# Identity matmuls, bias additions and orders of small steps at the join of two attention layers

**Profiler page.** How to read it: one execution, slowest core, us unless ns; L and a number is a source line. 1 busy time by engine, 2 the same in 40 slices (tenths; PEclk the granted TensorE clock), 3 DMA queues, 4 the chain that set the end, 5 groups by cost and what they waited for, 6 DMA issues and landing times.

```text
span 386.5 us, 8353 instructions; the slowest of 8 cores (383.1 to 386.5 us)
## 1 busy us (share of the span) xinstructions
PE 359.0 (93%) x2872; PEld 204.3 (53%) x2872; DVE 262.9 (68%) x732; ACT 280.6 (73%) x638; POOL 208.2 (54%) x313
## 2 busy tenths in 40 slices
PE   7979999999999999997887799999999899999995
PEld 7546666565676667665453142333334226666663
DVE  4787665576676766662789678878887415666666
ACT  1679999998987998998556466776775766556562
POOL 5588889888996673995731637010000004655551
PEclk9999999999999999999999899999999999999999
DMA  5646555543443433330000000000000000000000
GB/s 134 201 106 148 135 136 138 125 98 105 101 108 92 107 79 70 83 81 3 0 2 0 2 0 2 1 0 2 3 0 2 1 2 0 3 2 28 2 2 27
DMA packets 15257, 20.56 MB, mean 53 GB/s; under 512 B 2800, under 2 KB 9200, under 8 KB 15216
## 3 DMA queue, kind: packets, MB, share of 16 engines
q1 hardware_dynamic: 15072, 19.78, 21.3%
q10 hardware_dynamic: 144, 0.26, 0.2%
HBM read 7.71 MB, written 0.52 MB: 21 GB/s over the span
## 4 chain that ended last, share of the span: by engine, by line
PE 71%; DVE 14%; ACT 11%; issue 3%; POOL 1%; DVEq 0%; ACTq 0%; POOLq 0%
PE psum L1126 12%; PE psum L864 9%; PE psum L852 7%; PE psum L1677 7%; PE psum L1651 6%; PE psum L1137 5%; DVE at_neg_max L1865 5%; PE psum L1664 5%; PE psum L836 5%; PE psum L802 3%; ACT at_probT L954 3%; ACT at_prob L943 3%; PE psum L816 2%; DVE psum L1027 2%; PE psum L168 2%
## 5 line engine op out<-in xcount | busy, mean ns | idle before, releaser
L1865 DVE TENSOR_REDUCE at_neg_max<-psum 128x1 f32<-128x512 f32 x128 | 83.5, 685 | 18.9 <-PE psum L1651 18.6
L1041 POOL TENSOR_SCALAR at_prob<-at_prob,at_inv_total 128x128 f32<-128x128 f32 (+3 forms) x128 | 65.7, 531 | 32.9 <-DVE at_inv_total L1034 32.9
L1816 ACT ACTIVATE at_probT<-psum 128x1024 f32<-128x1024 f32 x64 | 62.6, 1022 | 25.7 <-PE psum L1664 25.5
L1027 DVE CUSTOM_DVE_ANT_0 psum<-psum,causal 128x512 f32<-128x512 f32 (+3 forms) x128 | 59.0, 523 | 31.2 <-PE psum L836 31.2
L943 ACT ACTIVATE at_prob<-psum,at_neg_max 128x512 f32<-128x512 f32 (+3 forms) x128 | 67.0, 550 | 11.2 <-DVE at_neg_max L1027 11.2
L1193 POOL TENSOR_TENSOR hidden_lo<-product,hidden_hi 128x512 f16<-128x512 f32 x33 | 37.6, 1158 | 39.1 <-ACT hidden_hi L1182 38.8
L1651 PE MATMUL psum<-keys,qT 128*128 128x512 f16 x128 | 45.3, 387 | 7.4 <-DVE at_neg_max L1865 6.5
L954 ACT ACTIVATE at_probT<-psum 128x512 f32<-128x512 f32 (+3 forms) x128 | 45.7, 454 | 1.1 <-PE psum L852 0.6
L852 PE MATMUL psum<-ident,at_prob 128*128 128x128 f32 x320 | 41.3, 276 | 2.8 <-POOL at_prob L1041 2.8
L1664 PE MATMUL psum<-at_qmT,keys 128*128 128x512 f16 x128 | 38.4, 385 | 4.4 <-ACT at_qmT L1783 2.8
L836 PE MATMUL psum<-at_key,at_query 128*128 128x128 f16 (+7 forms) x256 | 40.9, 299 | 0.3 <-ACT at_prob L943 0.2
(11 more groups left out here) (244 smaller groups left out, 786.4 us busy)
## 6 DMA issues: line engine op xcount, KB each, us to landing
at_key<-at_halves SPq DMA_DIRECT2D x60, 128.0 KB, 2.4
at_query<-at_halves SPq DMA_DIRECT2D x60, 64.0 KB, 2.0
loaded_moe<-in_moe SPq DMA_DIRECT2D x4, 512.0 KB, 4.4
loaded_moe_down<-in_moe_down SPq DMA_DIRECT2D x2, 512.0 KB, 4.2
keys<-in_keys SPq DMA_DIRECT2D x4, 256.0 KB, 3.2
loaded_qk<-in_qk SPq DMA_DIRECT2D x3, 256.0 KB, 9.5
loaded_v<-in_v SPq DMA_DIRECT2D x1, 512.0 KB, 3.7
loaded_w<-in_w SPq DMA_DIRECT2D x1, 512.0 KB, 9.4
```

The source lines that it names most:

```text
L1027: op = dve.tensor_tensor_reduce(out=self.place[i], in0=self.place[i], in1=mask, scale=-1.0, scalar=-MASKED, op0=ALU.add, op1=ALU.min, accu ...
L1041: op = pool.tensor_scalar(prob, prob, self.inv_total[j][:, i:i + 1], 1.0, ALU.mult, ALU.mult)
L1816: act.activation(self.probT[group % 2][:, s, 2 * half:2 * half + 2, :].rearrange("p k t -> p (k t)"), self.s_bank[half], ACT.Exp, scale=RO ...
L1865: dve.tensor_reduce(self.neg_max[group % 2][:, t, s:s + 1], self.max_bank[n % 2], AX_X, ALU.max, negate=True).then_inc(self.max_done, 1)
```

**Starting point.**

- median of 3 runs: 389.58 us (389.31 to 389.7)
- profiled execution: 388.47 us
- its span, slowest core (core 3): 386.5 us, granted clock 0.996
- core 2: 385.6 us, granted clock 0.994
- the other six cores: 383.1 to 384.1 us, granted clock 0.997 to 1.000
- TensorE matmul busy: 359.0 us (93%)
- VectorE, ScalarE, GpSimd busy: 262.9, 280.6, 208.2 us
- chain that ended last: TensorE 71%, VectorE 14%, ScalarE 11%, issue 3%, GpSimd 1%

**Reference program.**

```python
xn = layernorm(x)
x = x + attention(xn, Q, K, V, W) + gated_ffn(xn, w_gate, w_up, w_down)   # 16 heads of 64, causal softmax
xn = layernorm(x)
x = x + rotary_attention(xn, Wq, Wv, Wo, bo) + mixture(xn, router_w, ...)  # 16 heads of 8, keys of position only; 8 experts
# rotary_attention ends with: out @ Wo.T + bo
```

**Patch.** The last head's products move from GpSimd to VectorE, and in every unit the second head's reciprocals come ahead of the low half of the unit before. The last FFN product and the last low half come ahead of the seventh row maxima. The bias is added per sequence: for the first in two pieces beside the first attention, for the second behind the rotation and copies of that sequence's queries, where it was one addition over both right behind the second layer norm. The steps of the norm's statistics come one after each maxima instead of two. In slots 2 and 3 of group 0, six matmuls of the bf16 identity with itself stand at three places each, behind a wait for the FFN's sum, into the bank of y, which nobody reads before it is started anew.

```diff
--- before.py
+++ after.py
@@ -275,9 +275,9 @@
             ffn.vector_multiply(dve, 0, 0)
             at1.vector_maxima(dve, range(4, 6))
             ffn.vector_multiply(dve, 0, 1)
+            ffn.vector_multiply(dve, 0, 2)
+            at0.y_low(dve, at0.last)
             at1.vector_maxima(dve, range(6, at1.AHEAD))
-            at0.y_low(dve, at0.last)
-            ffn.vector_multiply(dve, 0, 2)
             at1.vector(dve)
 
             at1.take_sums(dve, "after", at1.LAST - 1)
@@ -303,7 +303,8 @@
             pool.wait_ge(norm0.lo_done, 1)
             w.split(pool, 0, 2)
             for g in range(2 * UNITS):
-                at0.normalise(pool, g)
+                if g < 2 * UNITS - 1:
+                    at0.normalise(pool, g)
                 gpsimd_behind(pool, c, g)
             for k in range(NHID):
                 ffn.gpsimd_gate(pool, 0, k)
@@ -375,8 +376,12 @@
         norm1.normalise(pool, 0, range(0, 3))
     elif g == 23:
         norm1.normalise(pool, 0, range(3, NB))
+    elif g == 24:
+        w.wait_constants(pool)
+        at1.add_bias(pool, 0, range(0, 2))
+    elif g == 25:
+        at1.add_bias(pool, 0, range(2, NB))
     elif g == 26:
-        w.wait_constants(pool)
         pool.wait_ge(at1.cleared, 2)
         pool.wait_ge(beside.queries_taken, 1)
         at1.turn_parts(pool, 0, H, at1.rotating, 0)
@@ -761,6 +766,7 @@
             sem, ("hi_done", "exp_done", "pT_copied", "val_copied", "y_hi_done"))
         self.max_done, self.lo_done, self.sums_inverted, self.prob_ready, self.y_lo_done, self.z_added = map(
             sem, ("max_done", "lo_done", "sums_inverted", "prob_ready", "y_lo_done", "z_added"))
+        self.last_prob_ready = sem("last_prob_ready")
         self.first_ready, self.first_hi, self.first_lo = map(sem, ("first_ready", "first_hi", "first_lo"))
         self.moved = [sem(f"moved{j}") for j in range(2)]
 
@@ -840,7 +846,10 @@
     def turn(self, pe, unit, j, k):
         g = 2 * unit.number + j
         bank, keys = self.pT_bank[k], self.TURNS[k]
-        pe.wait_ge(self.prob_ready, g + 1)
+        if g == 2 * UNITS - 1:
+            pe.wait_ge(self.last_prob_ready, 1)
+        else:
+            pe.wait_ge(self.prob_ready, g + 1)
 
         wait(pe, self.pT_copied, 3 * (g - 1) + k + 1)
         if bank is self.pT_bank[2]:
@@ -1033,13 +1042,13 @@
         dve.wait_ge(self.exp_done, 3 * (g + 1))
         dve.reciprocal(self.inv_total[j][:, :], self.total[j][:, :]).then_inc(self.sums_inverted, 1)
 
-    def normalise(self, pool, g):
+    def normalise(self, eng, g):
         j = g % 2
-        pool.wait_ge(self.sums_inverted, g + 1)
+        eng.wait_ge(self.sums_inverted, g + 1)
         for i in range(NB):
             prob = self.prob[j][i][:, :]
-            op = pool.tensor_scalar(prob, prob, self.inv_total[j][:, i:i + 1], 1.0, ALU.mult, ALU.mult)
-        op.then_inc(self.prob_ready, 1)
+            op = eng.tensor_scalar(prob, prob, self.inv_total[j][:, i:i + 1], 1.0, ALU.mult, ALU.mult)
+        op.then_inc(self.last_prob_ready if g == 2 * UNITS - 1 else self.prob_ready, 1)
 
     def y_low(self, dve, unit):
         dve.wait_ge(self.y_hi_done, unit.number + 1)
@@ -1074,9 +1083,11 @@
             if exists(unit + 1):
                 self.qk_low(dve, unit + 1, 1)
             self.c.beside.vector(dve, u, 3)
+            self.invert(dve, unit, 1)
+            if unit.number == UNITS - 1:
+                self.normalise(dve, 2 * UNITS - 1)
             if exists(unit - 1):
                 self.y_low(dve, unit - 1)
-            self.invert(dve, unit, 1)
             self.c.beside.vector(dve, u, 4)
 
 
@@ -1510,12 +1521,13 @@
     STEPS = (5, 5, 5, 5, 5, 5, 4, 4, 4, 4, 4, 4, 4, 4, 4, 4)
 
 
-    DOWN, NORM, NORM_FROM, NORM_AFTER_EACH = (0, 1), (0, 2), 22, 2
+    DOWN, NORM, NORM_FROM, NORM_AFTER_EACH = (0, 1), (0, 2), 22, 1
 
 
     PACK_HEADS = (4, 8, 12, 18)
     LAST = GROUPS - 1
     ROUTING = (4, 0)
+    WARM = ((0, 2), (0, 3))
 
     def __init__(self, nc, c, ctx):
         def sb(n, shape, dt=F32):
@@ -1745,12 +1757,14 @@
 
                     pe.wait_ge(self.c.ffn0.product_done, NHID)
                 self.scores(pe, group, s, 0)
+                self.stay_warm(pe, group, s)
                 for n in due[1]:
                     self.max_scores(pe, n)
                 if (group, s) == (0, 0):
                     self.c.attention0.project_out(pe, self.c.attention0.last)
                 self.down(pe, group, s, 2)
                 self.scores(pe, group, s, 1)
+                self.stay_warm(pe, group, s)
                 for n in due[2]:
                     self.max_scores(pe, n)
                 self.down(pe, group, s, 3)
@@ -1759,11 +1773,19 @@
                     self.turn_pairs(pe, group, s)
                 if group > 0:
                     self.weigh_values(pe, group - 1, s)
+                self.stay_warm(pe, group, s)
                 for n in due[3]:
                     self.max_scores(pe, n)
                 if late:
 
                     self.turn_pairs(pe, group, s)
+
+    def stay_warm(self, pe, group, s):
+
+        if (group, s) in self.WARM:
+            pe.wait_ge(self.c.ffn0.added, 1)
+            for _ in range(6):
+                pe.matmul(self.y_bank[:, 0:P], self.c.identb[:, :], self.c.identb[:, :], start=True, stop=True)
 
     def down(self, pe, group, s, t):
 
@@ -1899,7 +1921,7 @@
 
     def add(self, dve, at, b):
         dve.wait_ge(self.spare_filled, self.nth(at, "out"))
-        dve.wait_ge(self.bias_added, 1)
+        dve.wait_ge(self.bias_added, b + 1)
         x = self.c.x[:, b * NB:(b + 1) * NB, :]
 
         dve.tensor_tensor(x, self.spare.rearrange("p (t d) -> p t d", d=D), x, ALU.add).then_inc(self.spare_emptied, 1)
@@ -2003,20 +2025,27 @@
                            self.zero[:, :, :, :].broadcast_to([P, NB, n, GH * STRIP]), ALU.add
                            ).then_inc(self.strips_copied, 1)
 
+    def add_bias(self, pool, b, tiles):
+
+        c = self.c
+        pool.wait_ge(c.norm1.normed_ready, NB * (b + 1))
+        for t in tiles:
+            x = c.x[:, b * NB + t, :]
+            op = pool.tensor_tensor(x, x, c.bo[:, :], ALU.add)
+        if tiles.stop == NB:
+            op.then_inc(self.bias_added, 1)
+
     def gpsimd(self, pool):
         c = self.c
 
         c.norm1.newton(pool, 1)
         c.norm1.normalise(pool, 1)
-        pool.wait_ge(c.norm1.normed_ready, NT)
-        pool.tensor_tensor(c.x[:, :, :], c.x[:, :, :],
-                           c.bo[:, :].rearrange("p (a d) -> p a d", a=1).broadcast_to([P, NT, D]), ALU.add
-                           ).then_inc(self.bias_added, 1)
         for b in range(1, BATCH):
 
             pool.wait_ge(self.spare_emptied, self.nth(b - 1, "queries"))
             self.rotate(pool, 0, H, self.rotating, 2 * b, self.rotated_ready)
             self.copy_strips(pool, b)
+            self.add_bias(pool, b, range(NB))
             for group in range(b * NG, (b + 1) * NG):
                 for pair in range(2):
                     self.pack_pair(pool, group, pair)
```

**Estimate beforehand.** Bounds in turn: the last head's chain, VectorE's maxima in the second attention's first slots, the bias addition holding GpSimd; also core 3's low clock. 0.9 + 0.3 + 1.3 + 0.7 - 0.4 = 2.8 us: 389.6 becomes 386.8 us, range 384.6 to 389.2.

**Outcome.** Run time stayed within half a per cent, down by 0.47%.

The changed kernel takes 387.63 us (median of 12 runs) against 389.62 us (12 runs): ratio 0.9953, 95% interval 0.994 to 0.9966. It is 2.0 us faster; 2.8 us were forecast.

A forecast was written before the change was run, and what follows sets the result against it.

The forecast's parts named there:

- The clock: Identity matmuls fill TensorE gaps ahead of core 3's 0.75 clock stretch; at most 0.9 us, as core 2 ended at 385.6; 0.7 counted.
- The identity matmuls and the later norm: The 36 matmuls cost about 0.06 us each, mostly in TensorE's idle time; with the later norm 0.4 us lost.
- The strongest way to the other side: Matmuls and wait delay awaited maxima by 2 us, clock falls anyway, other gains absorbed: 390.6 us; slower by over 0.2%: 0.06.
- Moving the bias addition: VectorE's small cast, 1.99 us inside GpSimd's bias addition, takes about 0.19 elsewhere; moving the bias frees 1.8 us, 1.3 counted.
- The 0.5 us that a normalising product of GpSimd under that cast was to take back: Later norm steps push a normalising product of GpSimd under VectorE's cast, which may take back 0.5 of 1.8 us.
- The last head's products on VectorE: End of first attention: reciprocals first and products on VectorE, ready near 179.7 us instead of 181.93; 0.9 us counted, not 2.2.
- the third bank: End of first attention: TensorE's third bank is still being read until about 182 us, limiting the last head's gain.
- The order of the last FFN product: Second attention's first scores wait 1.54 us; the wait ends about 1 us earlier, VectorE's work is unchanged: 0.3 us counted.

**Why the total was near and the sum behind it wrong.**

**The main cause.** The kernel is as slow as its latest core, and before the change most executions had a core that TensorE's clock made late: in the profile, core 3 had a granted clock of 0.75 from 210 to 215 us (a spell of half clock, 1.2 GHz for 2.4), and ended at 386.5 us where six cores ended at 383.1 to 384.1 us. Of 352 core spans of that kernel in 44 executions, 67 were over 386 us, in 36 of the executions; all 67 had a mean clock of 0.996 or less over their span, as had only 4 of the 272 spans below 385 us. The change made these late cores rare (4 of 80 over 386 us, and none more than 2.5 us above its median of 384.8 us), which is worth 3 us of the kernel, and made every core about 1 us slower. The difference is the 2.0 us that were measured. That this is near the forecast of 2.8 us is luck: the clock was worth 2.3 us more than counted, the bias, the last head and the order of products together 2.3 us less, and the identity matmuls with the norm 0.7 us less.

The part that is enough for the gain is the smallest one: one step of the norm's statistics after each maxima instead of two. Alone, in the kernel before, it gave 386.28 us (ratio 0.9938, 0.9915 to 0.9961) with no core span of 72 over 386 us. Taken out of the change that had already lost its matmuls, it raised 386.07 us to 387.31 us and brought 12 late cores (spans more than 1.5 us above the median of their kernel) in 72 where there were 2 in 64. The identity matmuls with their waits also make late cores rare on their own (3 of 80), but cost each core 1.3 us, and with the norm's steps spread they buy nothing: the change without them takes 386.07 us, with them 387.63 us.

**The clock, counted at 0.7 us: wrong, about 3 us.** The forecast bounded it by the next core of the same profile, which ended at 385.6 us, 0.9 us before the slowest. But that core was late through a slow stretch of its own, at 10 to 15 us, while its clock was 1.00 from 210 to 215 us (core 2 of the kernel before, the clock is the 0.73):

```profile
10.00:15.00 5.00, 4.58 (x25) 2.54 (x26) 2.80 (x8) 1.36 (x3) 2.58 (x2) 0.73 0.90 264
```

A core that ends there is rare: 13 of the 352 spans lie between 385 and 386 us, 67 above. The five executions of the kernel before in which no core was late take 385.8 to 386.5 us against a median near 389.2 us. That difference of 3 us is what the clock was worth.

The Trainium skill, "TensorE: Matmul & The Clock Gate", section "What's actually happening", says of the start of a kernel that the number of matmuls at the low clock differs between runs of the same kernel. Here the same is seen in mid-kernel: the late cores change from execution to execution, and one profile shows one draw.

**The identity matmuls and the later norm, counted at 0.4 us lost: wrong, 1.3 us lost and up to 0.3 us gained.** The forecast put the matmuls into idle time of TensorE. But that idle time was TensorE waiting for VectorE, and VectorE waited in turn for the score blocks that the matmuls now delay: it is idle 0.82 us and 0.70 us where it was busy. From the first scores of slot 2 to those of the next group, slots 2 and 3 take 10.09 us with matmuls and waits, 9.33 us with the wait for the FFN's sum alone, 8.75 us with neither: 0.76 us for 36 matmuls, 0.58 us for the wait. The strongest way to the other side that the forecast named, matmuls and wait ahead of the maxima, did happen; it was outweighed. Spreading the norm's steps shortened the slots from 8.95 to 8.75 us. GpSimd's normalising came later and nobody waited longer for it.

**Moving the bias addition, counted at 1.3 us: wrong as a gain of every core, and unused here.** The cast on VectorE of 1.99 us that ended with GpSimd's bias addition stood on the core with the half-clock stretch. On a core at full clock it takes 0.18 us and is over about 1 us before the addition begins (core 7: 216.33 and 217.57 us): the stretch had pushed VectorE into it. So the blocked cast was a part of the price of that stretch: 3.4 us on the core in the profile before, 1.6 us on a core with the same stretch (clock 0.76) and the bias moved, where the cast took 0.18 us. Moved alone, the bias gave 387.82 us for 389.31 us. Once the stretch is rare it gives nothing that shows: with the norm's steps alone and the bias where it was, the kernel takes 386.28 us, and with everything but the matmuls 386.07 us. The 0.5 us that a normalising product of GpSimd under that cast was to take back did not come either: in the changed kernel the cast runs inside these products (217.70 us, the products from 217.21 us for 3.14 us) and takes 0.19 us, and so it did on the cores at full clock before (0.18 us).

The Trainium skill, "SBUF — State Buffer", section "Terms", states that VectorE and GpSimd share a port pair that one of them holds for a whole instruction while the other is blocked. The one cast that began 0.4 us into the 2.34 us addition and ended with it agrees. The casts of 0.18 and 0.19 us inside GpSimd's normalising products do not: not every GpSimd instruction kept VectorE from its work here. Three maxima that read PSUM took their usual 1.88 us while the addition began beside them (core 7).

**The last head's products on VectorE, counted at 0.9 us: right in direction, about 0.2 us.** The products were ready at 179.9 us on core 3, 2.0 us earlier. But on VectorE they now stand ahead of the low half of the unit before (179.88 us for 179.00 us), for which TensorE waits 0.54 us (0.18 us before) until it makes the values, and the third bank was free only afterwards, as the forecast said. Relative to the same point of the first attention, the last transposes end 0.2 us earlier.

**The order of the last FFN product, counted at 0.3 us: nothing that shows.** The wait of the second attention's first scores fell by 1 us as foreseen (1.54 to 0.56 us). On core 7 the first scores of slot 0 come 1.2 us earlier (193.82 to 192.66 us), but those of slot 1 only 0.2 us (199.06 to 198.89 us), and the gain of the last head is as large: VectorE has the same work to do.

**What is shown and what is not.** That the spacing of the norm's steps decides how often cores are late is shown by two opposite edits. That it does so through TensorE's idle time ahead of 212 us (1.06 us in one piece) is read from the traces, but no run changed that idle time by itself, and the spell near 212 us is in only two traces, each time right behind the 1.06 us. With the waits but no identity matmuls 8 of 72 core spans were late again; the one of them that was traced had full clock there, so this is no proof of the idle time. Nor is every late core one of the clock: in the profile after, the slowest is core 6, 385.4 us with a mean clock of 1.000.

**What to carry to other kernels.**

When a kernel's time is that of the slowest of several cores, compare a core at full clock before with one after, and count late cores over many executions, before giving a difference to any instruction: here the common path lost 1 us while the kernel gained 2. A long wait on the slowest core may be a consequence of what made it slow; look at the same instruction on another core first. Against a clock that falls, break up the work of the pacing engine that starves TensorE before adding matmuls: idle time of TensorE is only free for them if the engine it waits for does not wait for what stands behind them.

**What the runs showed of the hardware beyond what was expected.**

A spell of half clock in mid-kernel follows idle times of TensorE that are each short: on core 3 of the kernel before 0.49, 0.37, 1.06 and 0.24 us within 7 us, with matmuls busy for 3.76 us from 205 to 210 us, were followed by a clock of 0.75 from 210 to 215 us. The other seven cores had the same waits there and kept full clock. Identical instruction streams gave 67 of 352 core spans over 386 us, all at a mean clock of 0.996 or less, and 0.24 us less idle time, in smaller pieces, left none of 72 core spans over 386 us. Not every such spell costs time: cores 1 and 5 of the changed kernel had 0.66 and 0.67 from 20 to 25 us, a mean clock of 0.994, and ended at 384.7 us, like those at 1.000.

It mattered which GpSimd instruction stood beside VectorE's cast: it took 1.99 us beside a tensor_tensor of 2.34 us and 0.18 us inside the normalising tensor_scalar instructions of 3.12 us (kernel before, core 3 and core 7).
